# A gated attention and feed-forward block on one core: the first chunk cut in two halves of the tokens, small loads and low parts reordered

## The chip, the cores and the metric

The kernel runs on one core of one Trainium2 chip. The metric is the device time of one execution in microseconds (us), as a median of runs. Five engines work side by side, each through its own instruction stream in order, and they are held together by semaphores: PE (TensorE, matmuls into PSUM), ACT (ScalarE), DVE (VectorE), POOL (GpSimd) and SP (which only issues transfers here). ACT, POOL and SP each issue transfers from their own streams.

## The reference, cut to what matters

```python
xn = layernorm(x)                                  # x: (4, 512, 512), over the last axis
qkv = xn @ Wqkv + bqkv                             # one head, d = 128
s = softmax(q @ k.T / sqrt(d)) @ v @ Wo + bo
gate, up = xn @ (gate_t * gate_s[:, None]).T, xn @ (up_t * up_s[:, None]).T   # 1792 hidden columns
g = silu((silu(gate) * up) @ (down_t * down_s[:, None]).T)
out = x + s * g
```

## The kernel before, in words

The four batches of 512 tokens are computed one after the other. Each float32 operand of a matmul is split in two float16 parts: a high part (`hi`) and the low part that is left (`lo`). So every product takes two or three matmuls. The ternary weights `gate_t`, `up_t` and `down_t` are exact in float16 and stay on the chip.

For each batch the 1792 hidden columns are cut in 14 chunks of 128. On PE `gate_chunk(b, c)` makes 16 matmuls of 512 columns into one bank for gate and one for up. ACT takes the tanh of gate (`gate_tanh`), DVE multiplies gate and up together (`gate_chunk` of DVE, two instructions), ACT takes the high part (`take_hidden_hi`) and POOL the low part (`take_hidden_lo`). At the end of a batch `down_group` multiplies all of it with `down_w`. The attention of the batch is woven between the chunks by hand: `project_qk` and `project_v` of batch 0 and of the next batch, `scores`, `probs_times_v`, `project_o`. The order on each engine is simply the order in which its calls are written.

The change touches four places of batch 0.

*The opening.* SP loads the four 128-token tiles of x. DVE makes their statistics (`first_stats`, `first_variance`, ..., `first_newton`, the tiles interleaved), ACT normalizes tiles 0 to 2 (`first_apply`, after `first_shift`), DVE tile 3. PE turns each tile (`transpose_first_xn`) into PSUM, ACT copies the turned half (256 tokens) to `xn_hi` (`take_first_xn_hi`), DVE makes `xn_lo` (`take_first_xn_lo`). Dummy matmuls (`warm_up`) stand before and between the transposes. Then `first_chunk` does chunk 0 with all high parts first and the low parts after. Meanwhile the product of the two scale vectors (`gu_scale`) is squared and summed by ACT, added up over the partitions by PE (`GU_NORM_BANK`) and made a power of two by DVE (`root_of_two`); from it comes `hid_scale`, which the first DVE `gate_chunk` needs.

*POOL at chunk 3 of batch 0* issues the transfers of two weight blocks (`load_gate_up(6)`) and after them makes the low parts of q and k (`take_qkv_lo`), for which `scores(0)` waits on PE.

*DVE from chunk 8 to chunk 12 of batch 0*: the layer norm statistics of batch 2 (`layernorm_stats`, `layernorm_variance`, `layernorm_newton`) are spread between `gate_chunk(0, 8)` and `gate_chunk(0, 11)`, and `split_o(0)`, for which `project_o(0)` waits on PE, stands among them.

*ACT's first transfers* bring `gate_s`, `up_s` and `bqkv`; they are issued at the start, beside SP's loads of x.

Of the kernel before, what the change touches and what calls it, by code (L numbers as in the profile page):

```python
# [24 lines left out]
def gated_attention_ffn(nc, x, wqkv, bqkv, wo, bo, gate_t, up_t, down_t, gate_s, up_s, down_s, out):  # L25
# [9 lines left out]
    WARM_UP = (12, 9, 1, 2, 1, 3)  # L35
# [14 lines left out]
    with ExitStack() as ctx:  # L50
# [3 lines left out]
        def sem(name):  # L54
            return ctx.enter_context(nc.semaphore(name))
# [91 lines left out]
        GU_NORM_BANK = psum[:, 2, 0:1]  # L147
# [36 lines left out]
        first_shift_made = [sem(f"first_shift_made{t}") for t in range(TT - 1)]  # L184
# [124 lines left out]
        def _(pool):  # L309
# [23 lines left out]
            def take_qkv_lo(b, names):  # L333
                for n in names:
                    pool.wait_ge(qkv_hi_made, b * 3 + (n + 1))
                    nc.gpsimd.tensor_tensor(qkv_lo[:, n, :], qkv_f32[:, n, :], qkv_hi[:, n, :],  # L336
                                            ALU.subtract).then_inc(qkv_lo_made, 1)
# [6 lines left out]
            def take_hidden_lo(b, c):  # L344
                pool.wait_ge(hi_made, b * FC + (c + 1))
                nc.gpsimd.tensor_tensor(hid_lo[:, c, :], hidden[:, c % 2, :], hid_hi[:, c, :],  # L346
                                        ALU.subtract).then_inc(lo_made, 1)
# [4 lines left out]
            for b in range(B):  # L352
                for c in range(FC):
                    take_hidden_lo(b, c)
                    if b == 0 and c < 4:
                        load_gate_up(c + 3)
                    if b == 0 and c == 3:
                        take_qkv_lo(0, range(0, 2))
                    if b == 0 and c == 6:
                        take_rows_lo(1, range(0, HT))  # L360
                    if b == 0 and c == 7:
                        take_qkv_lo(0, range(2, 3))
                        take_rows_lo(1, range(HT, TT))
                    if b == 0 and 7 <= c < 7 + B:
                        load_down(c - 7)
                    if c == (10 if b == 0 else 6):
                        if b == 0:
                            pool.wait_ge(rows_loaded, 32)
                        add_bo(b)
                    if c == (11 if b == 0 else 7) and b + 1 < B:  # L370
                        take_qkv_lo(b + 1, range(0, 2))
                    if c == (12 if b == 0 else 8) and b + 1 < B:
                        take_qkv_lo(b + 1, range(2, 3))
                if b + 2 < B:
                    take_rows_lo(b + 2)

        @block.scalar
        def _(act):
# [5 lines left out]
            def take_first_xn_hi(h):  # L384
                act.wait_ge(xt_full, h + 1)
                for g in range(2):
                    nc.scalar.activation(first_part(xn_hi, h, g), xt_bank(h, g), ACT.Copy).then_inc(xhi_made, 1)
# [71 lines left out]

            act.dma_start(gate_s_sb[:], gate_s).then_inc(scales_loaded, 16)  # L460
# [10 lines left out]

            act.wait_ge(gu_scale_made, 1)
            nc.scalar.activation(qkv_hi[:, 1, 0:FC], gu_scale[:], ACT.Square,
                                 accum_out=square_parts[:, 2:3]).then_inc(gu_square_made, 1)
            for t in range(TT - 1):
                first_apply(t)
            take_first_xn_hi(0)
# [97 lines left out]
        def _(dve):  # L575
# [192 lines left out]
            dve.wait_ge(scales_loaded, 32)  # L768
            nc.vector.tensor_tensor(gu_scale[:], gate_s_sb[:], up_s_sb[:], ALU.mult).then_inc(gu_scale_made, 1)
# [30 lines left out]
            first_shift(2)  # L800
            nc.vector.tensor_scalar(tanh_scale[:], gate_s_sb[:], 0.5 / XN_SCALE, None,
                                    ALU.mult).then_inc(scales_made, 1)
            first_newton(3, 5)
            first_apply(TT - 1)
            dve.wait_ge(gu_norm_full, 1)
            root_of_two(norm_guess[:, 2:3], norm_inverse[:, 2:3], w_scale[:, 2:3], GU_NORM_BANK, gu_norm_step)
            take_first_xn_lo(0)
            dve.wait_ge(gu_norm_step, 3)
            nc.vector.tensor_scalar(hid_scale[:], gu_scale[:], w_scale[:, 2:3],
# [65 lines left out]
            layernorm_stats(2)  # L875
            gate_chunk(0, 9)
            split_o(0)
            layernorm_variance(2)
# [3 lines left out]
            layernorm_newton(2)  # L882
# [5 lines left out]
            dve.wait_ge(rows_made, 1)  # L888
            gate_chunk(0, 12)
# [51 lines left out]
        def _(pe):  # L941
# [129 lines left out]
            def first_chunk():  # L1071
                pe.wait_ge(gu_loaded[0], 32)
                pe.wait_ge(gu_norm_step, 1)
                for bank, w in ((gate_bank(0), gate_w), (up_bank(0), up_w)):
                    for j in range(HC):
                        pe.wait_ge(xhi_made, 2 + j // 2 + 1)
                        nc.tensor.matmul(bank, w[:, j, 0:P], xn_hi[:, 0, j, :], start=(j == 0), stop=False)
                for bank, w, full in ((gate_bank(0), gate_w, gate_full), (up_bank(0), up_w, up_full)):
                    for j in range(HC):
                        pe.wait_ge(xlo_made, 2 + j // 2 + 1)  # L1080
                        last = nc.tensor.matmul(bank, w[:, j, 0:P], xn_lo[:, 0, j, :], start=False, stop=(j == HC - 1))
                    last.then_inc(full, 1)
# [6 lines left out]
            warm_up(WARM_UP[0])  # L1089
            pe.wait_ge(gu_square_made, 1)  # L1090
            nc.tensor.matmul(GU_NORM_BANK, ones[:], square_parts[:, 2:3], start=True, stop=True).then_inc(gu_norm_full, 1)
            pe.wait_ge(identity_made, 2)
            for t in range(TT):
                warm_up(WARM_UP[1 + t])
                transpose_first_xn(t)
            warm_up(WARM_UP[1 + TT])
            first_chunk()
# [82 lines left out]
```

## Time and profile before

| | us |
|---|---|
| median of 3 runs | 375.38 (375.33 to 375.42) |
| the profiled execution, its own time | 375.57 |
| its span in the trace | 373.7 |

The span is what the instructions of the trace cover; 1.87 us of that execution's time lie around it. Times in the rows are us from the start of the span unless marked ns. PE is busy for 365.6 of the 373.7 us.

### The profile page before, as it was taken

How to read it: one execution, taken by the hardware profiler on the slowest of the kernel's cores; microseconds unless marked ns; L12 is line 12 of the kernel's file. 1: busy time of each engine (PE TensorE's matmuls, PEld its weight loads, DVE VectorE, ACT ScalarE, POOL GpSimd, SP SyncE). 2: the span in 40 equal slices, each digit the busy share in tenths (PEclk: the TensorE clock that was granted, in tenths of full speed). 3: DMA queues.
4: the chain of work that ended last, by engine and by line, in shares of the span. 5: the costliest groups of instructions: out<-in, count | busy, mean ns of one | idle time of the engine just before them, and what ended most of it. 6: DMA issues, size and time to landing. Idle time of an engine off the chain costs nothing.

```text
span 373.7 us, 5394 instructions
## 1 busy us (share of the span) xinstructions
PE 365.6 (98%) x2080; PEld 189.2 (51%) x2080; DVE 221.8 (59%) x455; ACT 138.6 (37%) x242; POOL 119.5 (32%) x113
## 2 busy tenths in 40 slices
PE   7999999899999999999999999999999999999996
PEld 7654464355475444554447444464447444444445
DVE  5678878885567645366737755234256755443336
ACT  2762563424114643323302744224211554334101
POOL 5067248655301143333600133443200123433100
PEclk9999999999999999999999999999999999999999
DMA  7999346940014545000012443000001450000011
GB/s 158 297 304 218 55 98 102 161 49 2 29 58 140 86 98 154 2 0 3 0 56 91 125 98 84 2 0 3 0 28 64 134 98 16 0 2 0 1 58 56
DMA packets 54585, 27.36 MB, mean 73 GB/s; under 512 B 39328, under 2 KB 48544, under 8 KB 54560
## 3 DMA queue, kind: packets, MB, share of 16 engines
q1 hardware_dynamic: 39504, 21.51, 21.7%
q0 software_dynamic: 14624, 5.51, 12.8%
q8 instruction: 16, 0.26, 0.3%
q10 hardware_dynamic: 432, 0.02, 0.1%
q14 instruction: 9, 0.07, 0.1%
HBM read 20.99 MB, written 4.19 MB: 67 GB/s over the span
## 4 chain that ended last, share of the span: by engine, by line
PE 87%; DVE 8%; ACT 2%; issue 1%; DMA 1%; SPq 0%; DVEq 0%
PE psum L944 49%; PE psum L1066 26%; PE psum L961 4%; PE psum L966 2%; DVE gate_act L722 1%; PE psum L1034 1%; PE psum L1031 1%; PE psum L1032 1%; DMA x_both<-in_x 1%; DVE hidden L728 1%; DVE x_both L668 1%; DVE qkv_hi L679 1%; PE psum L1015 1%; PE psum L1020 1%; PE psum L1014 1%
## 5 line engine op out<-in xcount | busy, mean ns | idle before, releaser
L346 POOL TENSOR_TENSOR hid_lo<-hidden,hid_hi 128x512 f16<-128x512 f32 x56 | 65.2, 1164 | 213.8 <-ACT hid_hi L452 213.8
L1066 PE MATMUL psum<-down_w,hid_hi 128*128 128x512 f16 (+2 forms) x336 | 88.8, 308 | 0.0
L1066 PE MATMUL psum<-down_w,hid_lo 128*128 128x512 f16 (+2 forms) x336 | 88.4, 308 | 0.0
L944 PE MATMUL psum<-xn_hi,up_w 128*128 128x512 f16 x220 | 83.4, 379 | 0.0
L944 PE MATMUL psum<-xn_lo,up_w 128*128 128x512 f16 x220 | 83.4, 379 | 0.0
L944 PE MATMUL psum<-xn_lo,gate_w 128*128 128x512 f16 x220 | 83.4, 379 | 0.0
L944 PE MATMUL psum<-xn_hi,gate_w 128*128 128x512 f16 x220 | 83.4, 379 | 0.0
L452 ACT ACTIVATE hid_hi<-hidden 128x512 f16<-128x512 f32 x56 | 35.2, 629 | 101.1 <-DVE hidden L728 101.1
L722 DVE SCALAR_TENSOR_TENSOR gate_act<-gate_act,psum 128x512 f32<-128x512 f32 x56 | 38.4, 685 | 53.1 <-ACT gate_act L447 53.1
L728 DVE SCALAR_TENSOR_TENSOR hidden<-gate_act,hid_scale,psum 128x512 f32<-128x512 f32 x56 | 41.9, 748 | 11.5 <-PE psum L944 10.4
L447 ACT ACTIVATE gate_act<-psum,tanh_scale 128x512 f32<-128x512 f32 x56 | 38.1, 680 | 23.3 <-PE psum L944 21.7
L1066 PEld LDWEIGHTS psum<-down_w,hid_lo 128*128 128x128 f16 x336 | 32.9, 98 | 20.9
L1066 PEld LDWEIGHTS psum<-down_w,hid_hi 128*128 128x128 f16 x336 | 32.8, 98 | 20.9
L457 ACT ACTIVATE probs<-probs 128x512 f32<-128x512 f32 (+2 forms) x24 | 11.7, 488 | 74.8 <-DVE probs L737 74.8
L944 PEld LDWEIGHTS psum<-xn_lo,up_w 128*128 128x128 f16 x220 | 21.5, 98 | 26.0
L944 PEld LDWEIGHTS psum<-xn_hi,up_w 128*128 128x128 f16 x220 | 21.5, 98 | 26.0
L737 DVE TENSOR_TENSOR probs<-psum,half_down_s 128x512 f32<-128x512 f32 (+2 forms) x24 | 12.3, 512 | 37.5 <-PE psum L1066 37.0
L944 PEld LDWEIGHTS psum<-xn_hi,gate_w 128*128 128x128 f16 x220 | 21.6, 98 | 25.3 <-DVE gate_act L722 0.7
L944 PEld LDWEIGHTS psum<-xn_lo,gate_w 128*128 128x128 f16 x220 | 21.5, 98 | 24.7
L679 DVE CAST qkv_hi<-wqkv_sb 128x512 f16<-128x512 f32 x12 | 8.8, 736 | 20.1 <-ACT wqkv_sb L393 10.7
L336 POOL TENSOR_TENSOR qkv_lo<-wqkv_sb,qkv_hi 128x512 f16<-128x512 f32 x12 | 14.5, 1212 | 10.1 <-DVE qkv_hi L679 10.1
L704 DVE SCALAR_TENSOR_TENSOR probs_lo<-probs,probs_scale,probs_hi 128x512 f16<-128x512 f32 x16 | 12.3, 772 | 7.1 <-DVE probs_scale L696 4.9
(128 smaller groups left out, 403.8 us busy)
## 6 DMA issues: line engine op xcount, KB each, us to landing
x_both<-in_x SPq DMA_DIRECT2D x16, 256.0 KB, 6.2
x_out<-in_x SPq DMA_DIRECT2D x16, 256.0 KB, 3.3
out<-x_out SPq DMA_DIRECT2D x12, 256.0 KB, 2.0
gate_w<-in_gate_t POOLq DMA_DIRECT2D x7, 256.0 KB, 8.3
up_w<-in_up_t POOLq DMA_DIRECT2D x7, 256.0 KB, 11.4
down_w<-in_down_t POOLq DMA_DIRECT2D x4, 448.0 KB, 7.9
wqkv_sb<-in_wqkv SPq DMA_DIRECT2D x2, 384.0 KB, 6.2
out<-x_out SPq DMA_DIRECT2D x4, 128.0 KB, 1.7
```

Of the source, the lines that this page charges most:

```text
L336: nc.gpsimd.tensor_tensor(qkv_lo[:, n, :], qkv_f32[:, n, :], qkv_hi[:, n, :], ALU.subtract).then_inc(qkv_lo_made, 1)
L346: nc.gpsimd.tensor_tensor(hid_lo[:, c, :], hidden[:, c % 2, :], hid_hi[:, c, :], ALU.subtract).then_inc(lo_made, 1)
L447: nc.scalar.activation(gate_act[:, c % 2, :], gate_bank(c), ACT.Tanh, scale=tanh_scale[:, c:c + 1]).then_inc(gtanh_made, 1)
L452: nc.scalar.activation(hid_hi[:, c, :], hidden[:, c % 2, :], ACT.Copy).then_inc(hi_made, 1)
L679: nc.vector.tensor_copy(qkv_hi[:, n, :], qkv_f32[:, n, :]).then_inc(qkv_hi_made, 1)
L704: nc.vector.scalar_tensor_tensor(out=probs_lo[:, t, :], in0=probs[:, t, :], scalar=probs_scale[:, t:t + 1], in1=probs_hi[:, t, :], op0=ALU ...
L722: nc.vector.scalar_tensor_tensor(out=gate_act[:, c % 2, :], in0=gate_act[:, c % 2, :], scalar=1.0, in1=gate_bank(c), op0=ALU.add, op1=ALU. ...
L728: nc.vector.scalar_tensor_tensor(out=hidden[:, c % 2, :], in0=gate_act[:, c % 2, :], scalar=hid_scale[:, c:c + 1], in1=up_bank(c), op0=ALU ...
L737: nc.vector.tensor_tensor(half_y[:, n % 2, lo:hi], down_bank(n, lo, hi), half_down_s[:, lo:hi], ALU.mult).then_inc(halfy_made, 1)
L944: last = nc.tensor.matmul(out, stationary, moving, start=(n == 0), stop=(n == len(terms) - 1))
L961: nc.tensor.matmul(bank, w[:, j, cols], xn_hi[:, b % 2, j, :], start=(j == 0 and w is wqkv_hi), stop=False)
L1066: last = nc.tensor.matmul(down_bank(n, lo, hi), half[:, c, bass.ts(t, P)], down_w[:, c, lo:hi], start=(c == 0 and half is hid_hi), stop=(c ...
```

## The change

The first chunk is done half by half of the tokens: high parts of tokens 0 to 255, then the transposes of tile 3, low parts of tokens 0 to 255, then the norm of the scales on PE, then high and low parts of the other 256 tokens. The dummy matmuls are 23 ahead of everything and one before each of tiles 1 and 2 and before the first half, in place of 12, 9, 1, 2, 1 and 3. ACT issues its three small loads only when the first tile of x has landed. `gu_scale` and everything that follows from it moves behind the statistics of x; tile 2 is normalized by DVE instead of ACT. `GU_NORM_BANK` moves to another bank. On POOL `take_qkv_lo(0, 0..1)` goes ahead of `load_gate_up(6)`. On DVE the statistics of batch 2 move behind `finish_attn(0)`, its variance and Newton steps behind the scaling of `half_down_s`.

```diff
-    WARM_UP = (12, 9, 1, 2, 1, 3)
+    WARM_UP = (23, 1, 1, 1)
...
-        GU_NORM_BANK = psum[:, 2, 0:1]
+        GU_NORM_BANK = psum[:, 4, 0:1]
...
                     take_hidden_lo(b, c)
+                    if b == 0 and c == 3:
+                        take_qkv_lo(0, range(0, 2))
                     if b == 0 and c < 4:
                         load_gate_up(c + 3)
-                    if b == 0 and c == 3:
-                        take_qkv_lo(0, range(0, 2))
...
+            act.wait_ge(x_loaded[0][0], 16)
             act.dma_start(gate_s_sb[:], gate_s).then_inc(scales_loaded, 16)
             act.dma_start(up_s_sb[:], up_s).then_inc(scales_loaded, 16)
             act.dma_start(bqkv_sb[:], bqkv).then_inc(bqkv_loaded, 16)
...
+            for t in range(HT):
+                first_apply(t)
+            take_first_xn_hi(0)
             act.wait_ge(gu_scale_made, 1)
             nc.scalar.activation(qkv_hi[:, 1, 0:FC], gu_scale[:], ACT.Square,
                                  accum_out=square_parts[:, 2:3]).then_inc(gu_square_made, 1)
-            for t in range(TT - 1):
-                first_apply(t)
-            take_first_xn_hi(0)
             take_first_xn_hi(1)
...
             first_stats(0)
             first_stats(1)
-            dve.wait_ge(scales_loaded, 32)
-            nc.vector.tensor_tensor(gu_scale[:], gate_s_sb[:], up_s_sb[:], ALU.mult).then_inc(gu_scale_made, 1)
             first_variance(0)
...
             for k in range(1, 6):
                 first_newton(2, k)
                 first_newton(3, k - 1)
-            first_shift(2)
+            dve.wait_ge(scales_loaded, 32)
+            nc.vector.tensor_tensor(gu_scale[:], gate_s_sb[:], up_s_sb[:], ALU.mult).then_inc(gu_scale_made, 1)
+            first_apply(2)
+            first_newton(3, 5)
             nc.vector.tensor_scalar(tanh_scale[:], gate_s_sb[:], 0.5 / XN_SCALE, None,
                                     ALU.mult).then_inc(scales_made, 1)
-            first_newton(3, 5)
-            first_apply(TT - 1)
+            first_apply(3)
+            take_first_xn_lo(0)
             dve.wait_ge(gu_norm_full, 1)
             root_of_two(norm_guess[:, 2:3], norm_inverse[:, 2:3], w_scale[:, 2:3], GU_NORM_BANK, gu_norm_step)
-            take_first_xn_lo(0)
             dve.wait_ge(gu_norm_step, 3)
+            dve.wait_ge(gu_scale_made, 1)
             nc.vector.tensor_scalar(hid_scale[:], gu_scale[:], w_scale[:, 2:3],
...
             gate_chunk(0, 8)
-            layernorm_stats(2)
             gate_chunk(0, 9)
             split_o(0)
-            layernorm_variance(2)
             gate_chunk(0, 10)
             dve.wait_ge(rows_loaded, 32)
             finish_attn(0)
-            layernorm_newton(2)
+            layernorm_stats(2)
             gate_chunk(0, 11)
...
             dve.wait_ge(rows_made, 1)
+            layernorm_variance(2)
+            layernorm_newton(2)
             gate_chunk(0, 12)
...
-            def first_chunk():
+            def first_chunk_hi(h):
+                cols = bass.ts(h, HS)
                 pe.wait_ge(gu_loaded[0], 32)
-                pe.wait_ge(gu_norm_step, 1)
                 for bank, w in ((gate_bank(0), gate_w), (up_bank(0), up_w)):
                     for j in range(HC):
-                        pe.wait_ge(xhi_made, 2 + j // 2 + 1)
-                        nc.tensor.matmul(bank, w[:, j, 0:P], xn_hi[:, 0, j, :], start=(j == 0), stop=False)
+                        pe.wait_ge(xhi_made, 2 * h + j // 2 + 1)
+                        nc.tensor.matmul(bank[:, cols], w[:, j, 0:P], xn_hi[:, 0, j, cols], start=(j == 0), stop=False)
+
+            def first_chunk_lo(h):
+                cols = bass.ts(h, HS)
                 for bank, w, full in ((gate_bank(0), gate_w, gate_full), (up_bank(0), up_w, up_full)):
                     for j in range(HC):
-                        pe.wait_ge(xlo_made, 2 + j // 2 + 1)
-                        last = nc.tensor.matmul(bank, w[:, j, 0:P], xn_lo[:, 0, j, :], start=False, stop=(j == HC - 1))
-                    last.then_inc(full, 1)
+                        pe.wait_ge(xlo_made, 2 * h + j // 2 + 1)
+                        last = nc.tensor.matmul(bank[:, cols], w[:, j, 0:P], xn_lo[:, 0, j, cols], start=False,
+                                                stop=(j == HC - 1))
+                    if h == 1:
+                        last.then_inc(full, 1)
...
             warm_up(WARM_UP[0])
+            pe.wait_ge(identity_made, 2)
+            transpose_first_xn(0)
+            warm_up(WARM_UP[1])
+            transpose_first_xn(1)
+            warm_up(WARM_UP[2])
+            transpose_first_xn(2)
+            warm_up(WARM_UP[3])
+            first_chunk_hi(0)
+            transpose_first_xn(3)
+            first_chunk_lo(0)
             pe.wait_ge(gu_square_made, 1)
             nc.tensor.matmul(GU_NORM_BANK, ones[:], square_parts[:, 2:3], start=True, stop=True).then_inc(gu_norm_full, 1)
-            pe.wait_ge(identity_made, 2)
-            for t in range(TT):
-                warm_up(WARM_UP[1 + t])
-                transpose_first_xn(t)
-            warm_up(WARM_UP[1 + TT])
-            first_chunk()
+            first_chunk_hi(1)
+            first_chunk_lo(1)
             gate_chunk(0, 1)
```

## Rows read from the trace of the kernel before

**Rows 1.** The page, part 1: busy time, share of the span, instructions.

```profile
PE 365.6 (98%) x2080; PEld 189.2 (51%) x2080; DVE 221.8 (59%) x455; ACT 138.6 (37%) x242; POOL 119.5 (32%) x113
```

**Rows 2.** Waits of PE, whole span, the last of four: total us, times, longest.

```profile
PE psum L944 <- POOL qkv_lo L336: 0.8, 1, 0.8
```

**Rows 3.** Timelines, 61 to 68 us: start, length, engine, line; in brackets idle before.

```profile
61.56 2.47 DVE L579 BATCH_NORM_STATS2 stats<-x_both 128x6 f32<-128x512 f32 x4
...
62.22 0.67 ACT L447 ACTIVATE gate_act<-psum,tanh_scale 128x512 f32<-128x512 f32 x1
...
63.94 0.68 DVE L722 SCALAR_TENSOR_TENSOR gate_act<-gate_act,psum 128x512 f32<-128x512 f32 x1
...
66.15 1.14 POOL L346 TENSOR_TENSOR hid_lo<-hidden,hid_hi 128x512 f16<-128x512 f32 x1 [1.53 <-ACT hid_hi L452]
...
66.67 0.91 DVE L710 CAST oT_hi<-wo_sb 128x512 f16<-128x512 f32 x1 [1.27 <-ACT wo_sb L434]
...
67.72 0.38 PE L1031 MATMUL psum<-wo_hi,oT_hi 128*128 128x512 f16 x1 [1.74 <-DVE oT_hi L710]
```

**Rows 4.** Timeline of PE, opening.

```profile
1.14 5.23 PE L1086 MATMUL psum<-ones 128*128 128x128 f32 x24 [1.14 <-POOL ones L311]
...
6.35 2.25 PE L1086 MATMUL psum<-ones 128*128 128x128 f32 x18
...
10.22 0.65 PE L950 MATMUL psum<-identity,x_both 128*128 128x128 f32 x4
...
11.92 0.60 PE L950 MATMUL psum<-identity,x_both 128*128 128x128 f32 x4
...
13.29 1.02 PE L1077 MATMUL psum<-xn_hi,gate_w 128*128 128x512 f16 x4
...
16.74 0.38 PE L944 MATMUL psum<-xn_hi,gate_w 128*128 128x512 f16 x1
```

**Rows 5.** Timeline of DVE, opening.

```profile
3.73 1.45 DVE L623 BATCH_NORM_STATS2 stats<-x_both 128x6 f32<-128x512 f32 x2 [3.73 <-DMA x_both<-in_x]
...
10.14 0.15 DVE L655 SCALAR_TENSOR_TENSOR shift<-mean_var,rstd 128x1 f32<-128x1 f32 x1
...
10.48 0.55 DVE L661 TENSOR_SCALAR x_both<-x_both,mean_var,rstd 128x512 f32<-128x512 f32 x1
10.94 0.15 DVE L758 TENSOR_SCALAR norm_guess<-psum 128x1 int32<-128x1 int32 x1
11.13 0.15 DVE L761 TENSOR_SCALAR norm_inverse<-norm_guess 128x1 int32<-128x1 int32 x1
...
11.66 1.29 DVE L674 TENSOR_TENSOR xn_lo<-psum,xn_hi 128x512 f16<-128x512 f32 x2 [0.19 <-ACT xn_hi L387]
```

**Rows 6.** Transfers issued 0.7 to 0.8 us: size, us to landing.

```profile
x_both<-in_x SPq DMA_DIRECT2D x1, 256.0 KB, 3.0
gate_s_sb<-in_gate_s ACTq DMA_DIRECT2D x1, 7.0 KB, 2.6
```

**Rows 7.** Timeline of ACT, opening.

```profile
12.55 1.08 ACT L387 ACTIVATE xn_hi<-psum 128x512 f16<-128x512 f32 x2 [0.44 <-PE psum L950]
```

**Rows 8.** Transfers issued 6.4 to 6.6 us.

```profile
wqkv_sb<-in_wqkv SPq DMA_DIRECT2D x1, 384.0 KB, 5.3
```

**Rows 9.** Timelines of DVE and POOL, 33 to 38 us.

```profile
33.01 0.54 DVE L679 CAST qkv_hi<-wqkv_sb 128x512 f16<-128x512 f32 x1 [0.94 <-ACT wqkv_sb L393]
33.79 1.28 DVE L679 CAST qkv_hi<-wqkv_sb 128x512 f16<-128x512 f32 x1 [0.24 <-ACT wqkv_sb L398]
34.98 2.22 DVE L608 TENSOR_TENSOR rs_t<-rs_y 128x4 f32<-128x4 f32 x1
...
33.21 0.79 POOL L319 DMA_DIRECT2D gate_w<-in_gate_t  x1
...
34.74 2.44 POOL L336 TENSOR_TENSOR qkv_lo<-wqkv_sb,qkv_hi 128x512 f16<-128x512 f32 x2
```

**Rows 10.** Timeline of DVE, 80 to 90 us.

```profile
86.13 0.43 DVE L679 CAST qkv_hi<-wqkv_sb 128x512 f16<-128x512 f32 x1 [2.08 <-ACT wqkv_sb L403]
```

More of the change, by code:

```diff
@@ L183, in gated_attention_ffn @@
         first_ln_step = [sem(f"first_ln_step{t}") for t in range(TT)]
-        first_shift_made = [sem(f"first_shift_made{t}") for t in range(TT - 1)]
+        first_shift_made = [sem(f"first_shift_made{t}") for t in range(HT)]
         first_xn_made = [sem(f"first_xn_made{t}") for t in range(TT)]
```

## The prediction

> **What bounds the kernel now.** I began with the busy times [rows 1]: PE is busy for 365.6 of 373.7 us. So it matters only when PE starts its real work and where it then stands still. The second view was the list of PE's waits. It has four entries: two lie in the opening; the third is `scores(0)` behind POOL's low parts, 0.8 us [rows 2]; the fourth is `project_o(0)` behind DVE's `oT_hi`, and its row in the timeline shows 1.74 us idle before 67.72 [rows 3]. After that PE never waits again. So whatever moves the work behind `project_o(0)` moves the end by as much. The third view was the chain of waits from 33 to 68 us: from the end of `project_qk(0)` to `project_o(0)` it runs through DVE, ACT and POOL and not through PE. So a gain on that chain reaches `project_o(0)`, as long as PE still waits there. The rest are timelines of single engines.
>
> Three places can move the end: the opening, `scores(0)` and `project_o(0)`.
>
> **The opening.** Before, the first real matmul starts at 13.29 and chunk 1 at 16.74 [rows 4]; 16 matmuls in 3.45 us are 0.216 us each, and half as wide ones, as I take it, 0.108. The halves leave PE's amount of work the same.
>
> What moves ahead: DVE works without a pause from the second tile's statistics on. The first tile is there at 3.73, the pair of statistics takes 1.45 [rows 5], some 0.73 each. The three small loads now come behind the first tile. From below this gains nothing. From above the first tile lands no sooner after its issue than the small load did, 2.6 instead of 3.0 us [rows 6], which is 0.4, and 0.07 comes from `gu_scale`, which leaves the head of DVE's queue (about half of the 0.15 of such an instruction, as they overlap): 0.5. If the second tile, which came 0.7 after the first, gains no more, d lies between 0.07 and 0.5. I take 0.4, near the upper end, because all three small loads lie in flight with the tiles. Call it d.
>
> What comes later, in times of before, from all of which d is then taken off:
> - Tile 1 is turned at 10.22, done at 10.87 [rows 4]. ACT needs 0.03 (11.92 + 0.60 to 12.55) and no longer normalizes tile 2 first, so `xn_hi` of half 0 starts at 10.90. Each of its two copies takes 0.54 [rows 7], and PE starts 0.74 after the copy's start (12.55 to 13.29).
> - `first_chunk_hi(0)`: first pair at 11.64, the rest after the second copy at 12.18; six times 0.108 gives 12.83.
> - Tile 3 is turned only now: some 0.5 us to the next slot, 13.33, done at 13.43. DVE has it ready: tile 2 normalized from 10.21 (after `gu_scale` in the slot of the shift at 10.14), tile 3 some 0.7 later, 0.55 each [rows 5], done about 11.45.
> - `first_chunk_lo(0)`: eight, 0.86, to 14.19. The low parts lie ready (two copies of DVE, 1.29 for both, from about 11.55 to 12.85).
> - The norm matmul, two passes of 0.125 (18 dummy passes took 2.25), to 14.44, at DVE 14.5. ACT's square was made behind `xn_hi` of half 0, before 12.5, so it is covered by 1.7 us.
> - DVE: three steps of 0.19 each (10.94 to 11.13) and `hid_scale`, to 15.2. Before, this lay in DVE's gap ahead of the low parts. Now `take_first_xn_lo(1)` is queued behind it, with high parts ready since about 14.5. So low parts of half 1 are made from 15.2 to 16.5.
> - `first_chunk_lo(1)`: after the second of them, with 0.14 to PE (67.58 to 67.72 [rows 3]), six matmuls, 0.65: 17.3.
>
> 17.3 against 16.74 is 0.56 later; less d it is **0.15 later** (0.0 to 0.5; five hand-overs guessed a little long would make it 0.25 sooner). The halves buy an earlier start of the matmuls, and the norm of the scales, now between the halves, spends it again. What is later on ACT in consequence, `gate_tanh(0, 0)` and the squares behind it, is needed by PE only after chunk 1, over 1 us of cover. ACT's moved loads are issued from about 3.4 on and have until 9.7; one of them took 2.6 us [rows 6], a larger one amid the weights 5.3 [rows 8]. Behind ACT's new wait stand those issues and `first_apply(0)`, which waits for DVE until about 8.6 anyway. SP's loads of batch 2 wait for the second turned half and go out some 0.5 later; their tiles are first read after 60 us.
>
> **The low parts ahead of the weight issues.** Before, q's high part is made at 33.55 (33.01 + 0.54), but POOL issues two weight transfers from 33.21 and starts the low parts at 34.74, both done at 37.18, 1.22 each [rows 9]. Now the first starts at about 33.6 and is done at 34.8. The cast of k's high part was ready to run at 33.79 and took 1.28. What it does beside a running POOL is shown at 66.67: 0.91 in place of 0.43 [rows 3, 10], done 0.29 after POOL's instruction. If it waits likewise, it ends at 35.1 to 35.25 and the second low part at 36.3 to 36.5: 0.7 to 0.9 sooner than 37.18. If it runs free, POOL goes straight on and is done at 36.04, 1.14 sooner. I take **0.85**, near the case that 66.67 shows. PE alone can gain no more than its idle 0.75 here, but DVE's Newton steps of batch 1, of which one stood from 34.98 until POOL was done (2.22), come free as much sooner, and they lead the chain to `project_o(0)`. The weight transfers go out 3 us later for chunk 12, which runs some 40 us on.
>
> The Trainium skill, page "SBUF — State Buffer", section "Who interferes with whom", states that DVE and GpSimd share a pair of ports as an exclusive lock, and that whichever instruction starts first holds it to its end. It speaks against part of this edit, as POOL now starts ahead of k's cast: by it the gain is 0.7 to 0.9, where a mere slowing down would leave up to 1.14. The trace agrees as far as the cast at 66.67 goes, 0.29 us past POOL's end.
>
> **The statistics of batch 2.** The four instructions take 2.47 us from 61.56, and DVE's `gate_chunk(0, 9)` starts behind them at 63.94. ACT's tanh for it is done at 62.89 [rows 3]. Without them it starts at 62.92: **1.02 sooner**, and with it ACT's high part, `evacuate_o`, POOL's low part from 66.15 (which holds the cast up) and the cast at 66.67. Both gains fit into PE's wait: 1.74 less 1.02 less 0.1 (0.85 against 0.75) leaves 0.6, so nothing is cut off. What is late next there is POOL's 1.14 us low part of chunk 9.
> Where they go: behind `finish_attn(0)` DVE has 2.47 us more in front of chunk 11, but arrives 1.0 earlier and is rid of the variance and Newton steps, which for batch 1 stood behind POOL as shown above. The variance and nine Newton steps, about 2.5 us, now stand in front of chunk 12. DVE idles 2.08 us before 86.13 [rows 10]; the first to wait is `down_group(0)`, which takes chunk 13's low part last of 14 in its first piece. I set this at nothing; with the cover gone it costs about the 1 us by which chunk 12 is late.
>
> **The sum.** +0.15 - 0.85 - 1.02 = -1.72. The profiled execution took 375.57, 0.19 above the median; with the sum it gives 373.85, and the median 375.38 gives 373.66. I say **373.7**. Its own range: opening -0.25 to +0.5, low parts -0.7 to -1.14, statistics -0.9 to -1.1, together 372.9 to 374.3.
>
> **Rivals.**
> 1. The opening gains too. If the small loads held up more than 0.4, or `hid_scale` is done before half 1 needs DVE, the halves save up to 0.86 (eight matmuls done before the rest is there): about 372.7. For it: the high parts of half 0 start 1.65 earlier than before. Against it: the queue on DVE between the halves.
> 2. One gain is given back, by a moved load, a low part or the statistics: scales landing late (5.3 us to landing, as above, from 4.6 on would be 9.9 in place of 9.7), or chunk 12 late at the down group. About 1 us: 374.7.
> 3. It gets slower by PE's clock. In the opening 24 passes take 5.23 us, 0.218 each, later 18 take 2.25, 0.125 each [rows 4], which is the half rate (1.2 GHz) and then the full one (2.4). Now only three pairs of dummy passes stand among the transposes where there were seven, and all the others are spent by 8.6. If the clock falls back before the first half and stays down until it rose in the opening, some 4.7 us after the start, half of that is lost, 2.35; with the whole first chunk at half rate 3.45. Then 376.0 to 377.1. It decides from a loss of 2.5 on. Against it: the gaps in PE's work stay under 1 us, and after the 1.74 idle at 67.72 the matmuls run on at full rate.
> 4. `project_o(0)` is held by something else once DVE is faster, and only the 0.75 of `scores(0)` remains: 374.8.
>
> **Chances.** Forecast 0.66, first rival 0.10, second 0.13, third 0.06, fourth 0.05. Range 372.8 to 374.9, which leaves the third and part of the first out. What a measurement here can tell from no change is 0.2%, 0.75 us, so faster means under 374.63: the forecast, the first and over half of the second and fourth: 0.86. Same 0.09, slower 0.05.
>
> **What would show it.** Opening: second tile's statistics about 0.4 earlier; first half's matmuls at about 11.3; a pause of PE ahead of the low parts of half 1, with DVE's root of two before them; chunk 1 within 0.5 us of 16.74. `scores(0)`: PE's wait on `qkv_lo` under 0.2. `project_o(0)`: still a wait on `oT_hi`, about 0.6. No new wait of PE behind it. I am wrong if chunk 1 starts more than half a us earlier, if PE's matmuls fall back to the half rate after 9 us, or if a wait turns up between 66 and 95 us.

## The result and the profile after

| | before | after |
|---|---|---|
| median | 375.32 us (375.18 to 375.42, 10 runs) | 373.64 us (373.42 to 374.81, 10 runs) |
| profiled execution | 375.57 us | 373.55 us |
| its span | 373.7 us | 371.7 us |

The ratio of the runs is 0.9959 [0.9949, 0.9969]: 1.68 us faster. The profiled execution of before lay 0.25 above its median and that of after 0.09 below, so the spans differ by 2.0 and the medians by 1.7. Three numbers settle where the 2.0 came from: the start of chunk 1 on PE, the start of DVE's `gate_act` of chunk 4, and PE's `project_o(0)`.

| | before | after | gained in this stretch |
|---|---|---|---|
| chunk 1 starts on PE | 16.74 | 16.73 | 0.01 |
| DVE's `gate_act` of chunk 4 | 38.76 | 37.78 | 0.97 |
| DVE's `gate_act` of chunk 9 | 63.94 | 61.94 | 1.02 |
| `project_o(0)` on PE | 67.72 | 65.74 | -0.02 |

Busy times of after, which answer to [rows 1], and all waits of PE, which answer to [rows 2]:

```profile
PE 364.8 (98%) x2092; PEld 189.4 (51%) x2092; DVE 217.8 (59%) x455; ACT 137.8 (37%) x241; POOL 119.3 (32%) x113
```

```profile
PE psum L1093 <- POOL ones L311: 1.1, 1, 1.1
PE psum L952 <- ACT x_both L381: 1.0, 1, 1.0
PE psum L1086 <- DVE xn_lo L675: 0.7, 2, 0.5
PE psum L1033 <- DVE oT_hi L711: 0.5, 1, 0.5
```

The wait of `scores(0)` on the low parts is gone, that of `project_o(0)` has shrunk from 1.7 to 0.5, and a wait on `xn_lo` is new. It lies in the opening. The timeline of PE there, against [rows 4]:

```profile
9.26 0.63 PE L952 MATMUL psum<-identity,x_both 128*128 128x128 f32 x4 [1.00 <-ACT x_both L381]
...
11.48 0.63 PE L1079 MATMUL psum<-xn_hi,gate_w 128*128 128x256 f16 x4
...
12.38 0.60 PE L952 MATMUL psum<-identity,x_both 128*128 128x128 f32 x4
12.82 0.60 PE L1086 MATMUL psum<-xn_lo,gate_w 128*128 128x256 f16 x4
...
15.46 0.39 PE L1086 MATMUL psum<-xn_lo,gate_w 128*128 128x256 f16 x2 [0.47 <-DVE xn_lo L675]
16.06 0.39 PE L1086 MATMUL psum<-xn_lo,gate_w 128*128 128x256 f16 x2 [0.20 <-DVE xn_lo L675]
16.29 0.60 PE L1086 MATMUL psum<-xn_lo,up_w 128*128 128x256 f16 x4
16.73 0.38 PE L946 MATMUL psum<-xn_hi,gate_w 128*128 128x512 f16 x1
```

The matmuls start at 11.48 instead of 13.29, but chunk 1 starts at the same time. The timeline of DVE, against [rows 5], says why:

```profile
3.63 1.29 DVE L624 BATCH_NORM_STATS2 stats<-x_both 128x6 f32<-128x512 f32 x2 [3.63 <-DMA x_both<-in_x]
...
11.21 1.29 DVE L675 TENSOR_TENSOR xn_lo<-psum,xn_hi 128x512 f16<-128x512 f32 x2
14.01 0.16 DVE L759 TENSOR_SCALAR norm_guess<-psum 128x1 int32<-128x1 int32 x1 [1.52 <-PE psum L1108]
...
14.58 0.23 DVE L811 TENSOR_SCALAR hid_scale<-gu_scale,w_scale 128x14 f32<-128x14 f32 x1
14.72 1.28 DVE L675 TENSOR_TENSOR xn_lo<-psum,xn_hi 128x512 f16<-128x512 f32 x2
```

DVE is idle for 1.52 us, waiting for the norm that PE multiplies between the halves; only after the root of two does it make the low parts of half 1, for which PE then stands still twice. What the first half waits for last is not ACT's copy, as the chain of waits of after shows (start, length, what):

```profile
4.50 0.91 POOL gate_w L319
5.41 6.03 DMA up_w<-in_up_t
11.44 0.05 issue
11.48 1.06 PE psum L1079 x8
```

The first block of `up_w` lands at 11.44. In before it was there at 10.5 (issued at 5.68, landed 4.8 later), long ahead of the first matmul at 13.29.

Around `scores(0)`, DVE and then POOL, against [rows 9] (the row of `qkv_hi` at 33.02 is the first of two casts):

```profile
33.02 0.91 DVE L680 CAST qkv_hi<-wqkv_sb 128x512 f16<-128x512 f32 x1 [0.57 <-ACT wqkv_sb L393]
34.19 1.11 DVE L609 TENSOR_TENSOR rs_t<-rs_y 128x4 f32<-128x4 f32 x1
35.33 1.08 DVE L612 SCALAR_TENSOR_TENSOR rs_u<-rs_t,var_eps 128x4 f32<-128x4 f32 x1
...
37.78 0.68 DVE L723 SCALAR_TENSOR_TENSOR gate_act<-gate_act,psum 128x512 f32<-128x512 f32 x1
```

```profile
32.50 1.15 POOL L346 TENSOR_TENSOR hid_lo<-hidden,hid_hi 128x512 f16<-128x512 f32 x1 [2.35 <-ACT hid_hi L452]
34.01 2.38 POOL L336 TENSOR_TENSOR qkv_lo<-wqkv_sb,qkv_hi 128x512 f16<-128x512 f32 x2 [0.36 <-DVE qkv_hi L680]
```

The low parts end at 36.39 instead of 37.18, 0.79 sooner. By then two Newton steps of DVE are over (36.41), where before only one was (37.20), so the chain behind them gains another 0.2.

At `project_o(0)`, DVE and PE, against [rows 3], and DVE at chunk 12 and at the down groups:

```profile
61.94 0.69 DVE L723 SCALAR_TENSOR_TENSOR gate_act<-gate_act,psum 128x512 f32<-128x512 f32 x1 [1.27 <-ACT gate_act L447]
...
64.68 0.92 DVE L711 CAST oT_hi<-wo_sb 128x512 f16<-128x512 f32 x1 [1.27 <-ACT wo_sb L434]
```

```profile
65.74 0.38 PE L1033 MATMUL psum<-wo_hi,oT_hi 128*128 128x512 f16 x1 [0.54 <-DVE oT_hi L711]
```

```profile
82.58 0.68 DVE L723 SCALAR_TENSOR_TENSOR gate_act<-gate_act,psum 128x512 f32<-128x512 f32 x1
...
93.01 0.69 DVE L738 TENSOR_TENSOR probs<-psum,half_down_s 128x512 f32<-128x512 f32 x1 [1.71 <-PE psum L1068]
```

Chunk 9 starts right on ACT's tanh, without the statistics. Chunk 12 comes behind the variance and the Newton steps; the down groups still find DVE idle, 1.71 us against 1.72 before, and PE's list of waits has none behind `project_o(0)`, so this costs nothing.

### The profile page after: what moved, and what is told of

Read it like the earlier page. It is cut to its first block, busy times and chain, and to the rows that moved or that the text cites. A ratio compares the mean times of both kernels' runs of the same rounds, so it can differ in the third digit from the quotient of the medians.

```text
span 371.7 us, 5420 instructions
## 1 busy us (share of the span) xinstructions
PE 364.8 (98%) x2092; PEld 189.4 (51%) x2092; DVE 217.8 (59%) x455; ACT 137.8 (37%) x241; POOL 119.3 (32%) x113
## 4 chain that ended last, share of the span: by engine, by line
PE 86%; DVE 7%; DMA 2%; ACT 2%; issue 1%; POOL 0%; SPq 0%; DVEq 0%; ACTq 0%
PE psum L946 49%; PE psum L1068 26%; PE psum L963 4%; PE psum L968 2%; DMA up_w<-in_up_t 2%; DVE gate_act L723 1%; PE psum L1036 1%; PE psum L1033 1%; PE psum L1034 1%; DVE hidden L729 1%; DMA x_both<-in_x 1%; DVE x_both L669 1%; DVE qkv_hi L680 1%; PE psum L1017 1%; PE psum L1022 1%
```

## The experiments

The kernel before ran beside each on the same chip, with medians of 375.3 to 375.5 us. The ratio is taken over all runs, so a few long ones move it, and it need not equal the ratio of the medians. The theory: the two later edits each shorten the one chain through DVE, ACT and POOL that PE waits for at `project_o(0)`, and add up; the opening gives nothing, because the norm of the scales stands between the halves.

| run | median, us (range, runs) | ratio to before |
|---|---|---|
| e1, opening only | 375.61 (375.23 to 376.68, 11) | 1.0014 [1.0005, 1.0022] |
| e2, low parts only | 374.26 (374.11 to 374.49, 9) | 0.9970 [0.9961, 0.9980] |
| e3, statistics only | 374.34 (374.01 to 374.52, 10) | 0.9970 [0.9959, 0.9981] |
| e4, both, old opening | 373.23 (373.00 to 373.27, 5) | 0.9945 [0.9933, 0.9957] |
| e5, norm behind half 1 | 372.84 (372.44 to 374.24, 6) | 0.9941 [0.9928, 0.9954] |
| e6, small loads first | 373.62 (373.46 to 375.19, 7) | 0.9964 [0.9951, 0.9977] |
| e7, weights sooner | 373.76 (373.34 to 374.22, 5) | 0.9959 [0.9947, 0.9971] |
| e8, few dummies | 375.66 (374.58 to 376.65, 12) | 1.0003 [0.9992, 1.0014] |
| e9, `wqkv` held | 376.31 (375.55 to 377.24, 12) | 1.0025 [1.0014, 1.0036] |
| e10, e5 with `up` later | 372.49 (372.15 to 376.64, 12) | 0.9942 [0.9921, 0.9963] |
| e11, e10 with 27 dummies | 372.91 (372.42 to 373.11, 6) | 0.9919 [0.9897, 0.9941] |

**e1, the opening alone.** All of the change but these two edits, which are left as before:

```diff
                     if b == 0 and c < 4:
                         load_gate_up(c + 3)
                     if b == 0 and c == 3:
                         take_qkv_lo(0, range(0, 2))
...
             gate_chunk(0, 8)
             layernorm_stats(2)
             gate_chunk(0, 9)
```

> Only the opening part of the change (halves, dummies, loads of the scales, gu_scale, tile 2 on DVE); low parts and statistics as before. Theory (the gain lies on the chain of DVE, ACT and POOL behind project_qk(0)): chunk 1 starts within 0.1 us of 16.74 as in the changed kernel, the waits at scores(0) and project_o(0) stay at 0.75 and about 1.74, time 375.3, at most 0.5 above where the first weight block lands late. Rival (the opening pays for a share of the gain): 374.8 or less.

PE's waits behind the opening:

```profile
PE psum L1033 <- DVE oT_hi L711: 1.4, 1, 1.4
PE psum L946 <- POOL qkv_lo L336: 1.2, 1, 1.2
```

It is slower, by 0.29 us at the median; chunk 1 starts at 16.75. So the opening is no gain, and the range of its cost that I gave (0 to 0.5) holds, but not its size. The expectation missed the waits: `scores(0)` waits 1.2 where I had 0.75, and `project_o(0)` 1.4 where I had 1.74. So the opening delays the low parts of q and k, although chunk 1 starts as early as in before; the rows of e4 below show how.

**e2, the low parts alone**, and **e3, the statistics alone.**

```diff
+                    if b == 0 and c == 3:
+                        take_qkv_lo(0, range(0, 2))
                     if b == 0 and c < 4:
                         load_gate_up(c + 3)
-                    if b == 0 and c == 3:
-                        take_qkv_lo(0, range(0, 2))
```

> Only the low parts of q and k ahead of the weight issues. Theory: DVE's Newton steps come free 0.8 us sooner or a little more, the whole chain to project_o(0) with them; 0.8 to 1.0 faster, 374.3 to 374.5. Rival (PE's idle at scores(0) is all there is to gain, and it comes back as a longer wait at project_o(0)): 375.3.

```diff
             gate_chunk(0, 8)
-            layernorm_stats(2)
             gate_chunk(0, 9)
...
             finish_attn(0)
-            layernorm_newton(2)
+            layernorm_stats(2)
             gate_chunk(0, 11)
...
+            layernorm_variance(2)
+            layernorm_newton(2)
             gate_chunk(0, 12)
```

> Only the statistics of batch 2 moved. Theory: gate_act of chunk 9 starts 1.02 us sooner and project_o(0) with it; 374.3. Rival (the moved instructions are paid back behind project_o(0), at chunks 11 to 13): 375.0 to 375.3.

e2 is 1.06 us under before, e3 0.98. In e2 PE still waits 1.53 at `project_o(0)`, as the statistics stand where they stood; in e3 0.74, and `scores(0)` waits its 0.8 unchanged.

**e4, both together, with the opening of before.** The edit is that of e2 and of e3.

> Low parts and statistics together, the opening as before. Theory: the two add up on one chain, about 2.0 faster, 373.3 to 373.5, so as fast as the whole change or a little faster, and with less spread. Rival (they overlap, or the opening carried a share): 373.9 or more.

The two add up: 1.06 and 0.98 alone, 2.09 together. And e4 is 0.41 under the whole change, with a scatter of 0.27 us. Its timelines of DVE and of POOL show what the new opening also spoils:

```profile
32.81 0.53 DVE L679 CAST qkv_hi<-wqkv_sb 128x512 f16<-128x512 f32 x1 [0.95 <-ACT wqkv_sb L393]
33.59 1.27 DVE L679 CAST qkv_hi<-wqkv_sb 128x512 f16<-128x512 f32 x1 [0.25 <-ACT wqkv_sb L398]
```

```profile
31.90 1.15 POOL L346 TENSOR_TENSOR hid_lo<-hidden,hid_hi 128x512 f16<-128x512 f32 x1 [2.34 <-ACT hid_hi L452]
33.42 1.16 POOL L336 TENSOR_TENSOR qkv_lo<-wqkv_sb,qkv_hi 128x512 f16<-128x512 f32 x1 [0.36 <-DVE qkv_hi L679]
34.94 1.16 POOL L336 TENSOR_TENSOR qkv_lo<-wqkv_sb,qkv_hi 128x512 f16<-128x512 f32 x1 [0.36 <-DVE qkv_hi L679]
```

Here POOL has nearly finished chunk 3's `hid_lo` (33.05) when q's cast starts, the cast takes 0.53, and POOL starts the first low part at 33.42. In after `hid_lo` runs until 33.65, over most of q's cast, which takes 0.91 and ends 0.28 behind it; POOL starts the low parts only at 34.01. The delay comes from the opening: ACT's first tanh starts 0.18 ahead of chunk 1 in after, 0.60 ahead in e4 (the first row is that of after, the second that of e4), because the gate bank is full only 0.44 before chunk 1 (16.29 to 16.73 in PE's rows above, four matmuls half as wide) and no longer 0.87 (15.68 to 16.55 in e4).

```profile
16.55 0.69 ACT L447 ACTIVATE gate_act<-psum,tanh_scale 128x512 f32<-128x512 f32 x1 [1.63 <-PE psum L1086]
```

```profile
15.95 0.69 ACT L447 ACTIVATE gate_act<-psum,tanh_scale 128x512 f32<-128x512 f32 x1 [1.69 <-PE psum L1081]
```

From this tanh to that of chunk 1 ACT works without a pause in both. The 0.60 between the two rows is there again in chunk 3: DVE's `gate_act` starts at 30.30 for 29.70, POOL's `hid_lo` at 32.50 for 31.90.

**e5, the norm of the scales behind the low parts of half 1.** From the kernel after:

```diff
             take_first_xn_lo(0)
+            take_first_xn_lo(1)
             dve.wait_ge(gu_norm_full, 1)
             root_of_two(norm_guess[:, 2:3], norm_inverse[:, 2:3], w_scale[:, 2:3], GU_NORM_BANK, gu_norm_step)
...
-            take_first_xn_lo(1)
```

> The changed kernel with one move on DVE: the root of two and hid_scale behind the low parts of half 1 instead of ahead of them. Theory (the norm of the scales between the halves eats what the halves save): DVE's low parts of half 1 start at about 13.65 instead of 14.72, PE no longer pauses 0.47 and 0.20 before them, chunk 1 starts at about 15.6 instead of 16.7 and all behind it moves along; 1.0 to 1.1 faster than the changed kernel, 372.6. Rival (ACT's copies or the landing of the first weight block hold the second half): less than 0.4 faster, 373.3.

```profile
13.56 1.29 DVE L675 TENSOR_TENSOR xn_lo<-psum,xn_hi 128x512 f16<-128x512 f32 x2 [1.16 <-ACT xn_hi L387]
```

The low parts are made at 13.56 instead of 14.72, PE's wait on `xn_lo` is gone, and chunk 1 starts at 15.61, 1.1 sooner. In the traces nearly all of it arrives: `project_o(0)` starts at 64.72 instead of 65.74. The median is 0.80 lower, less than the 1.0 to 1.1 expected, over six runs from 372.44 to 374.24. So one scalar chain between the halves cost 1.1 us at chunk 1. Against the old opening (e4) chunk 1 is 0.94 sooner and `project_o(0)` 0.71. The median is 0.39 lower than that of e4, but the ratios (0.9941 and 0.9945) do not tell the two apart.

**e6, the small loads at the start again**, and **e7, POOL's weights from the first tile on.** From the kernel after, one line each:

```diff
-            act.wait_ge(x_loaded[0][0], 16)
             act.dma_start(gate_s_sb[:], gate_s).then_inc(scales_loaded, 16)
```

> The changed kernel with the three small loads issued at the start again. Theory (they slow the first two tiles of x): the second statistics start 0.2 to 0.3 later, and everything up to chunk 1 with them; 0.2 to 0.3 slower than the changed kernel, 373.9. Rival (the loads cost the tiles nothing, the earlier start came from gu_scale's place alone): the same, 373.6, or faster, since the loads no longer meet the weights.

```diff
-            pool.wait_ge(x_loaded[0][1], 16)
+            pool.wait_ge(x_loaded[0][0], 16)
```

> The changed kernel with POOL's first weight loads released by the first tile of x instead of the second. Theory (the first block's landing now ends last ahead of the first half and scatters the times): the first block lands some 0.5 sooner, the first half's matmuls start on ACT's copy at about 11.3, the spread of the runs shrinks, but the median gains at most 0.2 because the norm still holds half 1: 373.4 to 373.6. Rival (the earlier issue slows the tiles of x): 373.8 or more.

e6 equals after (373.62 against 373.64), as the rival had it: the moved loads gain nothing measurable. Its profiled execution happened to be a long one, 374.8 us, and shows what can make a single run of the new opening long. PE's timeline, and the transfer (KB, us to landing):

```profile
12.71 0.61 PE L1078 MATMUL psum<-xn_hi,gate_w 128*128 128x256 f16 x4 [1.39 <-DMA up_w<-in_up_t]
```

```profile
up_w<-in_up_t POOLq DMA_DIRECT2D x1, 256.0 KB, 7.4
```

The same block, issued at 5.31 instead of 5.41, took 7.4 us instead of 6.0, and PE stood for it: chunk 1 started at 17.94, 1.2 later than in after. e7 equals after too, within the scatter; its median lies between what the theory and the rival gave. In its profile, its longest run, `up_w` landed at 11.03, sooner than in after, but the second tile came late. DVE's second statistics:

```profile
4.92 0.69 DVE L624 BATCH_NORM_STATS2 stats<-x_both 128x6 f32<-128x512 f32 x1 [0.99 <-DMA x_both<-in_x]
```

**e8, fewer dummy matmuls**, for the rival that PE's clock falls. From the kernel after:

```diff
-    WARM_UP = (23, 1, 1, 1)
+    WARM_UP = (6, 1, 1, 1)
```

> The changed kernel with 6 dummy matmuls in place of 23 ahead of everything. Theory (the full rate at the first chunk comes from what PE did before 8 us): the transposes and the first chunk run at half the rate, the 4 or so us up to the rise take twice as long, less the pauses that PE has anyway: 1.5 to 2.5 slower than the changed kernel, 375.2 to 376.1. Rival (the dummies are not needed, since the transposes and the first chunk raise the clock soon enough): under 0.5 slower, 373.6 to 374.1.

Its timeline of PE, and its busy times by stretches (length; PE, PEld, DVE, ACT, POOL; then granted clock, DMA share, GB/s):

```profile
9.31 1.09 PE L952 MATMUL psum<-identity,x_both 128*128 128x128 f32 x4 [5.25 <-ACT x_both L381]
```

```profile
9.00:12.00 3.00, 2.69 (x13) 2.72 (x14) 2.13 (x14) 1.16 (x3) 0.20 (x1) 0.50 1.25 288
12.00:15.00 3.00, 3.00 (x16) 2.50 (x15) 1.29 (x2) 0.99 (x4) 0.00 (x0) 0.50 1.20 299
15.00:18.00 3.00, 2.55 (x23) 1.91 (x21) 1.32 (x6) 1.91 (x4) 0.00 (x0) 1.00 1.20 306
```

After 5.25 us of idleness PE is granted 0.50, the lower level of 1.2 GHz, in the stretches from 9 to 15 us. The four transposes of the first tile take 1.09 instead of 0.63, and chunk 1 starts at 19.29. The median is 2.0 above that of after; the runs fall in two clusters, 374.6 to 374.8 and 375.6 to 376.7. So the third rival was a real one, and the 23 dummy matmuls (two passes each) at the start of the changed kernel keep it off.

**e9, the `wqkv` loads held back** until the first weight blocks have landed, to see if they are what slows `up_w`:

```diff
             sp.wait_ge(x_loaded[0][TT - 1], 16)
+            sp.wait_ge(gu_loaded[0], 32)
```

> The changed kernel with SP's loads of wqkv and all behind them held until the first block of gate and up weights has landed. Theory (the wqkv loads slow the first block, whose landing ends last ahead of the first half in some runs): up_w lands by 10.5 in place of 11.4, the runs lie within 0.3 us of each other, and the median comes down by 0.1 to 0.3, to 373.4; the held loads have cover up to the norms at 20 us. Rival (the landing scatters by itself, or the held wqkv is late for its squares): scatter as before, or 373.8 and more.

```profile
up_w<-in_up_t POOLq DMA_DIRECT2D x1, 256.0 KB, 6.1
```

With SP's loads of `wqkv` and all behind them held until 11.37, `up_w` still takes 6.1 us (6.0 in after). So in this execution they are not what slows it, and the theory has no support. The time itself rose because the held loads came too late: ACT's squares of `wqkv` wait 3.59 us for them, and PE 1.9 for ACT.

**e10, `up_w` needed later.** From e5: the first `up` block has a semaphore of its own, and the `up` matmuls of half 0 go behind the transposes of tile 3.

```diff
-            first_chunk_hi(0)
+            first_chunk_hi(0, gate_bank(0), gate_w, gu_loaded[0])
             transpose_first_xn(3)
+            first_chunk_hi(0, up_bank(0), up_w, first_up_loaded)
             first_chunk_lo(0)
...
-            first_chunk_hi(1)
+            first_chunk_hi(1, gate_bank(0), gate_w, gu_loaded[0])
+            first_chunk_hi(1, up_bank(0), up_w, first_up_loaded)
```

> The kernel with the norm behind the low parts of half 1, and besides the first up block with a semaphore of its own: gate's high parts of half 0, then the transposes of tile 3, then up's high parts. Theory (the landing of up_w scatters the runs, by up to 1.8 us): up_w may land 0.9 later without a pause, the slow outliers near 374.2 mostly go, and tile 3 is turned 0.4 earlier; median 372.4 to 372.6. Rival (the scatter comes from the tiles of x, which no order on PE changes): spread and median stay at 372.84 and over 1 us.

All waits of PE:

```profile
PE psum L1094 <- POOL ones L312: 1.1, 1, 1.1
PE psum L1035 <- DVE oT_hi L713: 0.5, 1, 0.5
PE psum L954 <- ACT x_both L383: 0.2, 1, 0.2
```

Chunk 1 starts at 15.30; the median of 372.49 is the lowest here, 2.8 us under before, though the ratio, which has the long runs in it, is no lower than that of e5. For four of its twelve runs lie between 373.56 and 376.64, 1.1 to 4.2 above the median. In this profile the first `up` matmul starts at 12.11 and the block is issued at 5.14; by my estimate even the longest landing seen (7.4 us, e6) would hold it up by only 0.4. So the landing of `up_w`, as far as it was seen, does not explain those runs. In the longest run the mean granted clock was 0.995, in the other three 0.999 to 1.0; the cause of those three stays open.

**e11, more dummy matmuls**, in case the clock is behind the scatter. From e10:

```diff
-    WARM_UP = (23, 1, 1, 1)
+    WARM_UP = (27, 1, 1, 1)
```

> The kernel with the norm and the up block later, with 27 dummy matmuls ahead of everything in place of 23, so that they end at about 9.1 in place of 8.3 and PE no longer idles ahead of the first tile. Theory (the scattered runs above 373.5, 4 of 12, are runs in which the clock falls among the transposes): at most 1 of 10 or more runs lies over 1 us above the median, median 372.4 to 372.5. Rival (they come from transfers landing late): about a third of the runs over 373.5 again, median 372.5 to 372.7, as the dummies can only get in the way.

In this profile the dummy passes last until 10.06, so the first transposes start at 9.89 instead of 8.98, and chunk 1 at 16.19 instead of 15.30. The median is 0.42 above that of e10 (before stood 0.25 higher beside it, so the ratios do not tell them apart). None of six runs lies far out, where four of twelve did; at that rate six in a row without one come about 1 time in 11 ((8/12)^6 = 0.09), which settles nothing.

## Why the prediction was right, and where it was not

**The mechanism held.** PE waits for one chain, and what the two later edits take off that chain arrives at the end in full. e2, e3 and e4 show each alone and their sum. The wait at `project_o(0)` stayed, 0.5 where 0.6 was forecast, and no new wait of PE turned up behind it. With the earlier start of chunk 1 taken off, `project_o(0)` comes 1.09, 0.99 and 2.10 sooner in the traces of e2, e3 and e4, and the medians fall by 1.06, 0.98 and 2.09.

**The statistics** were sized right: -1.02 forecast, -0.98 in e3, -1.02 in the trace.

**The low parts** were sized a little short: -0.85 forecast, -0.97 in the trace, -1.06 in e2. With the opening of before the step went as worked out: k's cast starts beside POOL, takes 1.27 and ends 0.28 behind it, and the low parts end at 36.10 (e4, whose chunk 1 starts 0.19 sooner than in before). In the changed kernel they end at 36.39, within the 36.3 to 36.5 that I gave, but by luck: there it was q's cast that was held, by chunk 3's low part, which the prediction did not look at. The term that I missed is the second Newton step that gets through before the low parts end. The rule of the Trainium skill that I weighed ("SBUF — State Buffer", section "Who interferes with whom") is that the engine whose instruction starts first keeps the shared ports to its end. The traces agree: k's cast in e4 and q's cast in after each started second and ended 0.28 behind POOL's instruction. In which order they start was the open part, and the opening changed it.

**The opening** is the step that failed in its size. In the trace it gave 0.01 sooner where I had 0.15 later; e1 says 0.29 later, and e4 against after 0.41. Three things are in this:
- The execution that I worked from had a late opening: its chunk 1 started at 16.74, while e2, e3 and e4, with the same code there, have 16.57, 16.69 and 16.55. A sum made against one execution takes over that execution's luck.
- d (by how much DVE's statistics come sooner) was set at 0.4, near its upper end, "because all three small loads lie in flight with the tiles". The second tile's statistics start at 4.27 on average with the loads ahead (before, e2, e3, e4, e6; 4.13 to 4.49) and at 4.10 with them behind (after, e1, e5, e8 to e11; 3.95 to 4.29). That is 0.17, and 0.07 more for `gu_scale`; between the two profiled executions of before and after it is 0.26 at the second tile and 0.34 at the third (6.22 to 5.88). In e7, where the weights go out sooner, the second statistics start at 4.92. And e6 finds no difference in the time.
- "What is later on ACT in consequence ... is needed by PE only after chunk 1, over 1 us of cover": the tanh starts 0.4 later, and the cover holds at chunk 1, but 17 us on the same delay pushes `hid_lo` of chunk 3 into q's cast. This is the step of the prediction that was wrong in kind, and not only in size. From e4 to after, chunk 1 is 0.18 later and `gate_act` of chunk 4 0.30 (37.48 to 37.78).

Within the opening the order of events went as forecast: DVE at the norm at 14.01 (14.1 with d taken off), `hid_scale` done at 14.81 (14.8), then the low parts of half 1. Two things went otherwise. Behind `hid_scale` the low parts took 1.2 instead of 1.3, and PE went on 0.06 behind the last of them instead of 0.14; so chunk 1 came at 16.73 for 16.9. And the landing of the first `up_w` block, which I named nowhere, now ends last ahead of the first half, which starts at 11.48 where I had about 11.3. Its cover was 2.8 us in before; PE's earlier start took 1.8 of it, and a landing that came 1.0 later in this execution took the rest.

**How the sum still met the median.** In the profiled executions the change brought 0.30 more than my sum (-2.02 for -1.72), of which the low parts are 0.12 and the opening 0.16. I then took off 0.19 to come from one execution to the median; the profiled execution of after lay 0.09 below its own median instead. The two errors of 0.3 cancel. Taken by medians, it is the terms that cancel: -1.06 and -0.98 add up to nearly e4's -2.09, and the new opening costs 0.41 on top, so -1.68 came from a gain 0.2 larger and a cost 0.26 larger than I had put in. That 373.64 met 373.66 so closely is luck.

**The rivals.** The first (the halves save up to 0.86) did not come, but e5 shows that it needed only the norm behind half 1. The third (the clock) did not come either; e8 brings it about. I read a half clock out of the opening's dummy passes (0.218 each, then 0.125, [rows 4]); the column of the granted clock shows 1.00 there, so for those first microseconds that reading rests on the passes alone. The second (about 1 us given back) did not come, though a little of it showed: chunk 3's low part held q's cast, and `gate_act` of chunk 4 lost 0.12 more than chunk 1 did. Nothing of the fourth showed.

## What to carry to other kernels

When the consumer of a stage is moved forward, list every producer anew: transfers and side computations that were covered by microseconds can become the last to arrive, and a short scalar chain placed between two halves can cost the whole gain of halving. A delay of a few tenths on an engine that seems covered travels along the chunk pipeline until it meets a shared resource; follow it to the next place where PE waits. Before a sum is trusted to 0.2 us, compare the same untouched stretch in more than one execution.

## What the runs showed of the hardware

- A DVE step of 128x4 elements takes 0.16 us by itself and 1.08 to 1.15 beside one of POOL's 128x512 subtractions (after, e4). Two of POOL's back to back held one such step for 2.22 in before [rows 9] and 2.23 in e3, while in after two steps (1.11 and 1.08) got through beside two of them. What decides between the two was not found.
- The same 256 KB weight block, issued by POOL at 4.4 to 5.7 us, took from 4.8 us (before) to 7.4 (e6) to land; with SP's `wqkv` loads held back it took 6.1 (e9, one execution). What sets it was not found.
- Single runs with the new opening lie 0.6 us and more above their medians (after 2 of 10, e1 2 of 11, e5 1 of 6, e6 2 of 7, e10 4 of 12; none in e7 and e11, of 5 and 6; e8 and e9 left aside), all but one of them at a mean granted clock of 0.999 or more; with the old opening none of 24 (e2, e3, e4) lies over 0.23 above. The kernel before has six such runs in 87, all at a mean clock of 0.995. Two of the longer runs with the new opening were profiled: in e6 the landing of `up_w` made it long, in e7 (0.46 above its median) the landing of the second tile. What made the others long is not shown.
